# A vision tower on one core: PSUM slots of the last experts, order in the first attention, third attention in halves

**Profiler page.** How to read it: one execution, slowest core, us unless ns; L and a number is a source line. 1 busy time by engine, 2 the same in 40 slices (tenths; PEclk the granted TensorE clock), 3 DMA queues, 4 the chain that set the end, 5 groups by cost and what they waited for, 6 DMA issues and landing times.

```text
span 402.6 us, 6907 instructions
## 1 busy us (share of the span) xinstructions
PE 319.2 (79%) x2703; PEld 250.6 (62%) x2703; DVE 212.7 (53%) x651; ACT 102.3 (25%) x234; POOL 81.9 (20%) x94
## 2 busy tenths in 40 slices
PE   4779999698999997319999999115899539598995
PEld 4774458555678885218999999013687425465664
DVE  1487508889676353575222222089623783356554
ACT  0035430024325224004323322006332232211010
POOL 4031500246220000028655422100000010000000
PEclk9985999799899999556999999756557957699999
DMA  8993000050000006504999950380000000000001
GB/s 246 278 343 98 0 0 3 2 176 1 2 2 2 0 2 220 202 23 134 281 309 306 315 167 31 106 283 0 0 2 3 2 1 2 0 2 1 0 2 45
DMA packets 21933, 36.15 MB, mean 90 GB/s; under 512 B 2683, under 2 KB 16683, under 8 KB 21771
## 3 DMA queue, kind: packets, MB, share of 16 engines
q1 hardware_dynamic: 19313, 30.78, 24.3%
q0 software_dynamic: 1824, 4.36, 3.2%
q10 hardware_dynamic: 762, 0.54, 0.5%
HBM read 32.67 MB, written 3.13 MB: 89 GB/s over the span
## 4 chain that ended last, share of the span: by engine, by line
PE 62%; DVE 23%; DMA 6%; issue 4%; POOL 2%; ACT 2%; SPq 1%; DVEq 0%; POOLq 0%
PE slot L742 7%; PE slot L758 5%; PE slot L665 5%; PE slot L747 4%; PE slot L693 3%; PE slot L607 3%; DMA area_a<-patches 3%; DVE stats L1360 3%; PE slot L573 3%; PE slot L670 3%; PE slot L457 2%; PE slot L385 2%; PE slot L822 2%; PE slot L500 2%; PE slot L599 2%
## 5 line engine op out<-in xcount | busy, mean ns | idle before, releaser
L1007 POOL TENSOR_TENSOR rstd<-var_eps,half_neg 111x3 f32<-111x3 f32 x20 | 17.3, 868 | 176.3 <-DVE var_eps L1367 83.8
L1730 DVE TENSOR_TENSOR area_c<-area_c,slot 128x384 f32<-128x384 f32 x19 | 10.5, 554 | 49.5 <-ACT area_c L1245 49.5
L665 PE MATMUL slot<-x_t,area_a 128*128 128x333 f32 (+1 forms) x72 | 23.6, 474 | 4.5 <-DVE area_c L1752 4.2
L1075 POOL DMA_INDIRECT area_c<-xs_dram,area_d x19 | 21.0, 1106 | 24.4 <-issue 24.4
L1085 POOL DMA_INDIRECT ys_dram<-area_c,area_d x19 | 18.7, 983 | 32.0 <-DVE area_c L1737 32.0
L789 PE MATMUL slot<-ident_bf,xn 111*96 111x111 bf16 x24 | 3.2, 306 | 25.3 <-DVE xn L1790 25.3
L693 PE MATMUL slot<-area_b,area_c 128*111 128x192 f32 (+1 forms) x108 | 20.9, 336 | 1.3 <-DVE h L1762 1.3
L665 PEld LDWEIGHTS slot<-x_t,area_a 128*128 128x128 f32 x72 | 14.4, 213 | 11.8 <-issue 8.1
L1752 DVE TENSOR_TENSOR area_c<-area_c,slot 128x333 f32<-128x333 f32 (+1 forms) x18 | 7.5, 459 | 23.8 <-ACT area_c L1265 23.8
L1233 ACT ACTIVATE area_c<-slot,norm_wide_sb 128x128 f32<-128x128 f32 x38 | 11.9, 363 | 30.5 <-PE slot L731 30.4
L693 PEld LDWEIGHTS slot<-area_b,area_c 128*111 128x111 f32 (+1 forms) x108 | 15.4, 165 | 6.6 <-issue 4.8
(11 more groups left out here) (278 smaller groups left out, 709.1 us busy)
## 6 DMA issues: line engine op xcount, KB each, us to landing
area_e<-w_gate_up SPq DMA_DIRECT2D x12, 576.0 KB, 6.1
area_a<-w_gate_up SPq DMA_DIRECT2D x7, 576.0 KB, 5.6
area_e<-w_down SPq DMA_DIRECT2D x12, 288.0 KB, 4.8
area_a<-patches SPq DMA_DIRECT2D x6, 336.0 KB, 11.9
area_a<-w_down SPq DMA_DIRECT2D x7, 288.0 KB, 4.3
area_b<-patch_cols SPq DMA_DIRECT2D x2, 999.0 KB, 12.4
area_a<-w SPq DMA_DIRECT2D x1, 1728.0 KB, 10.0
area_b<-w SPq DMA_DIRECT2D x1, 864.0 KB, 10.9
```

Of the source, the lines that this page charges most:

```text
L665: mm(slots[side][:, g, 0:live_cols(g)], w13_wide[:, e, side * FF1:(side + 1) * FF1], x_t[:, 0, gcols(g, live_cols(g))], start=True, stop=F ...
L1007: nc.gpsimd.tensor_tensor(rstd[:, norm, gt(g)], ve[:, norm, gt(g)], half_neg[:, gt(g)], ALU.pow).then_inc(S["norm_rstd"], 1)
L1075: nc.gpsimd.indirect_dma_start(xb[:, n % XB, :], None, xs_dram, bass.IndirectOffsetOnAxis(ap=source_u[:, n:n + 1], axis=0)).then_inc(S[f"b ...
```

**Old kernel.**

| | before |
|---|---|
| time, median of three runs | 400.78 us |
| profiled execution, its own time | 404.42 us |
| its span in the profile | 402.6 us |
| TensorE busy (PE) | 319.2 us, 79% |
| VectorE busy (DVE) | 212.7 us, 53% |
| ScalarE busy (ACT) | 102.3 us, 25% |
| GpSimd busy (POOL) | 81.9 us, 20% |
| chain of waits that ended last | PE 62%, DVE 23%, DMA 6%, issue 4% |
| mean granted clock of TensorE | 0.847 of full speed |

**Reference program.**

```python
h = tok(x)                                   # patches -> 16 x 37 x 192
h = h + decay_attention(layernorm(h))        # first: silu(q), silu(k), silu(v); energy * decay; gate; Wo; layernorm
h = h + ffn0(layernorm(h))                   # second attention, then 16 experts, top 2
h = h + bitlinear_attention(layernorm(h))    # third
h = h + ffn1(layernorm(h))                   # last experts: 8, top 2, and a shared one

def bitlinear(x, w, g):                      # third attention, qkv and projection
    xn = rmsnorm(x, g)
    xq = activation_quant(xn)                # 127 / max|xn| per row, rounded
    wq = weight_quant(w)                     # -1, 0, 1 times a scale
    return xq @ wq.T

# third attention, 12 heads of 16
attn = softmax(q @ k.T * D ** -0.5)
out = bitlinear(attn @ v, w_proj, g_proj)

# last experts
scores = sigmoid(x @ gate_weight.T)          # two groups of four, then two experts of eight
y = sum over e of cw[e] * (silu(x @ w1[e].T) * (x @ w3[e].T)) @ w2[e].T
z = silu(x @ sw1.T) * (x @ sw3.T) @ sw2.T    # the shared expert
out = y + z
```

**Change tried.** TensorE's program:

- `rows_to_columns` can be given a slot. In the last experts the turned rows of both groups and the logits take the first slots, the shared expert's two up slots come after the first two; the logits of a group are computed ahead of its up passes.
- In the first attention the energies of the sixth tile come ahead of the projection of the first group; VectorE's program follows.
- In the third attention the scores, turned probabilities and first attended tile of group 0 come ahead of the quantised projection of group 1, and the tiles of group 1 follow. ScalarE's and VectorE's programs follow: VectorE defers the statistics of group 1 until the keys and queries of group 0 are made, and quantises group 0 for the projection ahead of the divisions of group 1.
- The three `busy` products ahead of each `turn_probs3` are gone. New ones: 13 behind the slot numbers, 3 ahead of each of the first two turned blocks, 50 ahead of the first turned integers of the third attention, 10 ahead of the last, 7 ahead of the last experts' first turned rows.
- ScalarE issues a one-element SiLU after the router's exponential and after the last sigmoid.

```diff
@@ -384,9 +384,10 @@
                 for _ in range(products):
                     mm(bank, ident_bf[:], on_tiles(ident_bf[:], 4), start=True, stop=True)
 
-            def rows_to_columns(src, g, key, ready, *freed_by):
-
-                slot = take(pe, key, *freed_by)
+            def rows_to_columns(src, g, key, ready, *freed_by, slot=None):
+
+                if slot is None:
+                    slot = take(pe, key, *freed_by)
                 for c, rows in enumerate((128, KT)):
                     for i, t in enumerate(group_tiles(g)):
                         last = tr(slot[0:rows, c, i * ROWS:(i + 1) * ROWS], src[:, t, c * 128:c * 128 + rows],
@@ -503,9 +504,9 @@
 
             for t in range(TILES):
                 pe.wait_ge(S["qk1_silu"], 3 * (t // GROUP) + 3)
+                energies(t)
                 if t == TILES - 1:
                     project_out1(0)
-                energies(t)
                 if t:
                     decay_values(t - 1)
             decay_values(TILES - 1)
@@ -654,7 +655,6 @@
 
                 rows = images_of(t) * SEQ
                 slot = take(pe, ("probs_t3", t), ("probs_t3", t + 1))
-                busy(slot[:, 1, :], 3)
                 pe.wait_ge(S["probs"], 2 * TILES + t + 1)
                 for q in range(4):
                     last = tr(slot[0:rows, 0, q * ROWS:(q + 1) * ROWS], p3[:, t % PB, q, 0:rows], ident[0:ROWS, 0:ROWS])
@@ -714,6 +714,7 @@
                     last = mm(slot[:, 0, 0:2 * BLOCKS], at_position[0:rows, n, :],
                               block_id[0:rows, n].rearrange("p a n -> p (a n)"), start=(n == 0), stop=(n == 2 * TILES - 1))
             last.then_inc(S["slot_ids_done"], 1)
+            busy(slot[:, 1, :], 13)
 
 
             pe.wait_ge(S["tern_summed"], 2)
@@ -725,8 +726,10 @@
                 blocks = STAGES[when]
 
                 def turn_block(n):
+                    slot = take(pe, (when, "turned", n), ("block_columns", n + 1))
+                    if n < 2:
+                        busy(slot[:, 1, :], 3)
                     pe.wait_ge(S[f"block_in{n % XB}"], 16 * (n // XB + 1))
-                    slot = take(pe, (when, "turned", n), ("block_columns", n + 1))
                     for c in range(2):
                         last = tr(slot[:, 0, c * BLOCK:(c + 1) * BLOCK], xb[:, n % XB, c * 128:(c + 1) * 128], ident)
                     last.then_inc(S["block_turned"], 1)
@@ -781,8 +784,9 @@
 
             def turn_ints(g, n):
 
+                slot = take(pe, ("ints_t", n), ("ints_t_ready", n + 1))
+                busy(slot[:, 1, :], (50, 0, 0, 10)[n])
                 pe.wait_ge(S["quantised"], n + 1)
-                slot = take(pe, ("ints_t", n), ("ints_t_ready", n + 1))
                 view = slot[:].bitcast(BF16)
                 for c in range(2):
                     for i, t in enumerate(group_tiles(g)):
@@ -848,31 +852,42 @@
                 last.then_inc(S["o3_turned"], 1)
 
 
-            project_ints(0)
-            for t in range(TILES):
-                if t == 1:
-                    project_ints(1)
-                pe.wait_ge(S["qk3_scaled"], 2 * (t // GROUP) + 2)
-                scores3(t)
-                if t >= 1:
-                    turn_probs3(t - 1)
-                if t >= 2:
-                    pe.wait_ge(S["v3_edges"], 2)
-                    pe.wait_ge(S["v3_scaled"], (t - 2) // GROUP + 1)
-                    attend3(t - 2)
-                if t >= 3:
-                    turn_back3(t - 3)
             def project_out3(g):
                 pe.wait_ge(S["ints_t_ready"], 2 + g + 1)
                 project_rows(q_int_t, tern[:, :, TERN_OUT:], g, ("attn3", g), "attn3_done", ("h3_ready", g + 1))
 
-            turn_probs3(TILES - 1)
-            turn_back3(TILES - 3)
-            pe.wait_ge(S["v3_scaled"], GROUPS)
-            attend3(TILES - 2)
-            attend3(TILES - 1)
-            turn_back3(TILES - 2)
-            turn_back3(TILES - 1)
+            project_ints(0)
+            pe.wait_ge(S["qk3_scaled"], 2)
+            scores3(0)
+            scores3(1)
+            scores3(2)
+            turn_probs3(0)
+            turn_probs3(1)
+            pe.wait_ge(S["v3_edges"], 1)
+            pe.wait_ge(S["v3_scaled"], 1)
+            attend3(0)
+            project_ints(1)
+            turn_probs3(2)
+            attend3(1)
+            turn_back3(0)
+            pe.wait_ge(S["qk3_scaled"], 4)
+            scores3(3)
+            attend3(2)
+            turn_back3(1)
+            scores3(4)
+            turn_probs3(3)
+            turn_back3(2)
+            scores3(5)
+            turn_probs3(4)
+            pe.wait_ge(S["v3_edges"], 2)
+            pe.wait_ge(S["v3_scaled"], 2)
+            attend3(3)
+            turn_probs3(5)
+            turn_back3(3)
+            attend3(4)
+            turn_back3(4)
+            attend3(5)
+            turn_back3(5)
             turn_ints(0, 2)
             project_out3(0)
             turn_ints(1, 3)
@@ -882,24 +897,31 @@
             pe.wait_ge(S["w_ff1_loaded"], 64)
             order = [EXPERTS1] + list(range(EXPERTS1))
 
-            shared = []
-            for g in range(GROUPS):
-                pe.wait_ge(S["x_normed"], 6 + g + 1)
-                rows_to_columns(xn, g, ("x4_t", g), "x_turned", ("x_t_ready", 8 + 2 * g + 2))
-                if not shared:
-                    shared = take_up(0)
-                pe.wait_ge(S["x_t_ready"], 8 + 2 * g + 1)
-                up_wide_pass(shared, order[0], g)
-                pe.wait_ge(S["x_t_ready"], 8 + 2 * g + 2)
-                up_tall_pass(shared, order[0], g)
-                if g == 0:
-                    logits = take(pe, "logits1", ("logits1_sigmoid", GROUPS))
+            def logits_of(g):
                 for c in range(2):
                     for i, t in enumerate(group_tiles(g)):
                         side = half(0) if c else slice(0, 128)
                         last = mm(logits[0:ROWS, g, i * EXPERTS1:(i + 1) * EXPERTS1], x_t[side, c, tile_cols(t)],
                                   wr1_sb[side, c, :], start=(c == 0 and i == 0), stop=(c == 1), skip_group_check=True)
                 last.then_inc(S["logits1_done"], 1)
+
+            turned = [take(pe, ("x4_t", 0), ("x_t_ready", 8 + 2))]
+            busy(turned[0][:, 1, :], 7)
+            pe.wait_ge(S["x_normed"], 6 + 1)
+            rows_to_columns(xn, 0, None, "x_turned", slot=turned[0])
+            logits = take(pe, "logits1", ("logits1_sigmoid", GROUPS))
+            turned.append(take(pe, ("x4_t", 1), ("x_t_ready", 8 + 4)))
+            shared = take_up(0)
+            pe.wait_ge(S["x_t_ready"], 8 + 2)
+            logits_of(0)
+            up_wide_pass(shared, order[0], 0)
+            pe.wait_ge(S["x_normed"], 6 + 2)
+            rows_to_columns(xn, 1, None, "x_turned", slot=turned[1])
+            up_tall_pass(shared, order[0], 0)
+            pe.wait_ge(S["x_t_ready"], 8 + 4)
+            logits_of(1)
+            up_wide_pass(shared, order[0], 1)
+            up_tall_pass(shared, order[0], 1)
             for n in range(1, EXPERTS1 + 2):
                 if n <= EXPERTS1:
                     feed_up(n, order[n])
@@ -1220,6 +1242,7 @@
                 columns(("m_t", g), 4 + g + 1, g, m_t, "m_t_ready", norm=1)
             act.wait_ge(S["top0_ready"], 1)
             fn(pair_w[:, 1, :], rt[0][:, :, 0], ACT.Exp).then_inc(S["router_exp"], 1)
+            fn(table_first[:], half_neg[0:1, 0:1], ACT.Silu)
 
             def run_blocks(when):
                 blocks = STAGES[when]
@@ -1280,7 +1303,7 @@
                               view[0:KH, c, 0:3 * 112].rearrange("p (i x) -> p i x", x=112)[:, :, 0:ROWS], ACT.Copy)
                 last.then_inc(S["ints_t_ready"], 1)
 
-            def scales_and_values(g):
+            def scales3(g):
                 int_columns(g, g)
                 act.wait_ge(S["dq_done"], 3 * g + 3)
                 cols = live_cols(g)
@@ -1290,6 +1313,8 @@
                     last = fn(dq_wide[g][:, 0:cols // SEQ, n, :], src.rearrange("p (i s) -> p i s", s=SEQ), ACT.Copy,
                               scale=const("triple")[:, n:n + 1])
                 last.then_inc(S["dq_ready"], 1)
+
+            def values3(g):
                 act.wait_ge(S["v3_done"], g + 1)
                 act.wait_ge(S["v3_edges"], g + 1)
                 src = by_tile(slot_of[("v3", g)])
@@ -1309,20 +1334,33 @@
                    slot_of[("attend3", t)][:, 0, 0:COLS].rearrange("p (m n) -> p m n", m=3)[:, :, 0:rows],
                    ACT.Copy).then_inc(S["o3_columns"], 1)
 
-            scales_and_values(0)
-            for t in range(TILES):
+            def exps3(t):
                 act.wait_ge(S["below_max"], t + 1)
                 p = p3[:, t % PB, :, 0:images_of(t) * SEQ]
                 fn(p, p, ACT.Exp).then_inc(S["probs"], 1)
-                if t == 0:
-                    scales_and_values(1)
-                if t >= 1:
-                    turned_probs3(t - 1)
-                if t >= 2:
```

(58 more changed lines are left out.)

**After the run.** Change in run time: -4.4%.

The changed kernel takes 384.07 us (median of four runs, 380.9 to 390.56) against 400.96 us beside it: 16.9 us less, a ratio of 0.9558 with a 95% interval of 0.9464 to 0.9652. The prediction had 384 us.

The account below looks back on a forecast made before the run. TensorE was taken to bound the third attention and the last experts. The terms 6.8 + 2 + 6.1 + 1.3 + 0.3 = 16.5 us gave a forecast of 384 us, range 376 to 391.

Parts of the forecast that it names:

- Six sets, three at each clock, are 6.8 us, and nearly all of it lies on the path: Third attention: taking out 18 filler products ahead of the probability turns saves 6.8 us, as TensorE has no idle time there.
- 2 us for both together: Third attention: order in halves plus a clock kept up by new filler gain 2 us, VectorE's serial chain then limiting.
- The attention's sum: Third attention: 6.8 us from removed filler and 2 us from halves and clock, 8.8 us forecast for both terms.
- The last experts: First slots for turned rows and logits remove a 4.22 us wait and low-clock passes: 4.2 + 1.9 = 6.1 us.
- The first experts: Thirteen filler products ahead let the first up pass run in about 1.5 us instead of 2.77 us: 1.3 us.
- The first attention: Its new order is worth 0.3 us, as its second projection still follows an idle gap.
- The strongest way to a slower kernel: New filler overruns gaps at low clock, halves wait twice for the second group: 403 us; chance of slower 0.02.

**Why the time came out as predicted, though its main terms did not.**

**The main cause is the third attention's order in halves.** Added alone to the kernel before, it took 399.79 us down to 391.90 (ratio 0.9826, 0.9780 to 0.9872). Put back alone in the changed kernel, the old order took 394.42 us where the changed one has 384.07. Without the 18 filler products on either side, old order against halves was 401.55 against 395.51 us. Three comparisons, 6 to 10 us of the 16.9. In the old order TensorE makes the scores of all six tiles, the second group's projection, five turned and four attended tiles before group 0's last tile is turned back, and VectorE's chain for the projection (statistics, quantising) can't begin before that. In halves it needs the same projection, but only five tiles' scores, four turned and three attended. The chain began 33.0 to 33.4 us after the first quantised rows instead of 41.8 to 44.6, with or without the new filler, and took 0.9 to 2.2 us longer once begun. The normalising for the last experts began 50.8 to 52.2 us after the first quantised rows in the four traces of halves, 58.6 to 61.4 us in three of the old order.

**The step that failed: "Six sets, three at each clock, are 6.8 us, and nearly all of it lies on the path".** The sets are the 18 filler products ahead of the third attention's turned probabilities. They did lie on a saturated engine, but taking them out alone gave 401.55 against 399.79 us, ratio 1.0061 (1.0016 to 1.0105). Without them the granted clock stayed at 0.50 for the whole stretch from 284 to 307 us and a tile cost 5.59 us; with them the clock rose during the stage, and a tile then cost 3.73 us, filler included. The prediction priced the products at their own length with the clock unchanged, when the clock was what they were there to change.

**The term that was mis-sized: "2 us for both together".** That was the order of the halves and a better clock. The order alone measured 7.0 to 7.9 us. The prediction saw that VectorE's chain would become the limit, but not that it would start 8.8 to 11.6 us earlier; the two VectorE rows that show it, the first quantised rows and the statistics of group 0, were not among those it rested on.

**The attention's sum.** 8.8 us were forecast for both terms. Put together on the kernel before, the order in halves without the 18 products, they are worth 4.3 us (395.51 against 399.79 us, ratio 0.9903), not 8.8.

**The last experts: right mechanism, half the size.** 6.1 us were forecast, because turned rows and logits take the first PSUM slots. The wait of 4.22 us for VectorE's hidden product is gone and the up passes behind it take 2.26 us instead of 4.05, as forecast. But the part alone was worth 3.1 us (396.69 against 399.79 us, ratio 0.9927). In the changed kernel's trace the seven filler products run at the low clock, 3.19 us, and the turn behind them starts 1.04 us after the rows are ready. Then TensorE needs 12.66 us (316.39 to 329.05) to the second expert's up pass, where before it was busy from 332.64 to 343.35, 10.71 us. The logits take 2.48 us instead of 1.43 at the low clock, and ahead of them TensorE waits 1.19 us for ScalarE's columns of the turned rows. 6.1 less 1.0 and less 1.95 is 3.1 us. Neither loss belongs to the mechanism: in the changed kernel without the 50 products the seven ran at 0.24 us each, the turn started 0.05 us after the rows, the logits took 1.59 us, and from the ready rows to the end it took 64.4 us, where the changed kernel has 67.0 and the four kernels with the old slots 70.1 to 71.5. That is some 5.7 us of the 6.1, in one execution.

**The first experts: more than forecast.** 1.3 us were forecast from the first up pass, and it does take 1.50 instead of 2.77 us. From the slot numbers to the loads of the results the three kernels with the new filler there need 80.3 to 80.7 us, the five without it 82.4 to 83.3. That is 1.7 to 3.0 us. The tall pass behind the first (0.94 instead of 1.65 us) belongs to it, which the prediction left out. No run had this part alone.

**The first attention: 0.3 us forecast, 0.3 to 1.2 us in the trace** (22.18 us from the first energies to the turned rows, in the changed kernel and without its 50 products; five kernels with the old order need 22.52 to 23.41. The third kernel with the new order has 23.18, in an execution 6.8 us over its median). Behind it, up to the slot numbers, the three kernels with the new order need 89.9 to 90.6 us where those five need 91.75 to 92.18, with a granted clock of 1.00 instead of 0.94 from 100 to 130 us in every one of them. So another 1.1 to 2.3 us go with this part of the change, in code that it doesn't touch and that the prediction priced at nothing. What in the first attention sets the clock there was not tried and stays open.

**That the total met is in part luck.** The parts measured by themselves were too small: 4.3 us where 8.8 were forecast, 3.1 where 6.1 were. The two early parts were larger, some 3 to 6 us by the traces where 1.6 were forecast. Added up that is 10 to 14 of the 16.9 us. A difference of the size that is left shows in one place: the order in halves was worth 6.0 us without the 18 products on the kernel before, but 10.3 us in the changed kernel. Whether the other changes make it worth more, or whether this is the spread of four runs each (the interval of the ratio, 0.9464 to 0.9652, is 7.5 us wide), stays open. The 7 and the 10 new filler products were not taken out by themselves.

**The strongest way to a slower kernel** was that the new filler runs at the low clock, overruns its gaps and delays the turns behind it. On the path it does so once in the changed kernel, by 1.04 us. The 50 products took 12.36 us, 0.25 us each and so mostly at the high clock, and ended 1.2 us ahead of the integers. Taking them out showed no difference (383.58 against 384.07 us): their clock is lost before the scores begin.

**What to carry to other kernels.**

Filler on a saturated TensorE is not priced by its length: look at the granted clock of the stretch with and without it, and take it out alone before counting it as a gain. Where a serial chain on another engine follows a pipelined loop, ask what that chain's first piece really needs and order the loop so that it comes first; here that was worth 6 to 10 us, and no filler that was tested by itself moved the time by more than 3.6 us. Filler that is to warm the clock should end right ahead of the work (its effect was gone here behind a gap of 3.4 us), and where it may start at the low clock its cost is to be counted there: seven products took 3.19 us in one kernel and 1.68 in another.

**What the runs showed of the hardware.**

A busy TensorE was not enough to raise its clock. In the kernel before without the third attention's 18 filler products it was busy, by the profile, for 22.98 of 23 us (284 to 307 us) with products of 64 rows by 37 columns and small turns, and the granted clock was 0.50 throughout, its lower level of 1.2 GHz. The Trainium skill, "TensorE: Matmul & The Clock Gate", section "What's actually happening", says that the default state is throttled and that activity releases it. By that rule the clock should have risen in this stretch; here it did not. What made the difference is not shown: with the 18 filler products among the same work it rose, but in the order of halves it rose without them too (1.00 from 295 to 301 us, TensorE busy for 5.42 of 6 us).

The moment of the rise is not fixed by the code. The same third attention, 18 products included, had its clock up from about 296 us in one kernel (only the last experts changed; 31 us after its first quantised rows) and from 307 us in another (the kernel before; 37 us after them), and the stage was 2.8 us shorter in the first, 58.6 against 61.4 us. The fall isn't either: behind the same gap of 2.92 us in the first attention, the 18 products of the second projection, not filler, took 3.15 us in one of the three kernels with the new order, 4.83 and 5.97 us in the others. Some of the spread of a few microseconds between executions of one kernel (397.2 to 407.15 us for the kernel before) may come from there.

The raised clock did not outlast a gap of 3.4 us: integers' products at the high clock until 267.7 us (8 in 1.30 us), the scores from 271.10 us at the low one, 72 in 6.94 us, as long to the digit as in a kernel without the warming products. But a gap isn't needed for a fall: in the same trace TensorE had no gap over 0.60 us between 290 and 295 us, and the granted clock went from 1.00 (288 to 294 us) to 0.55 (295 to 302 us).
